# A bag-of-ids two-layer network: one order of the count bursts in all turns, and the last tile's output in three pieces

## The edit

All turns use one list of places, with the four bursts before products 20, 27, 31 and 35; turn 0 follows the same order as the others, and the first tile's bursts of tile 1 each stand one chunk earlier. VectorE, not ScalarE, widens the digits of tile 2. In the last tile the products of the first half of hT are made for three pieces (columns 512 to 624, 0 to 255, 256 to 511; one count bank each) as soon as that half is there, then those of the second half; each piece is added by itself and stored by itself, the middle one issued by ScalarE.

```diff
+LAST_PIECES = ((CUT, CLASSES), (0, CUT // 2), (CUT // 2, CUT))
-FIRST_HI_BEFORE = [26, 29, 34, 39]
-HI_BEFORE = [24, 31, 35, 38]
+HI_BEFORE = [20, 27, 31, 35]
...
-            sp.wait_ge(y_ready, TILES)
-            store(TILES - 1, 0, CUT)
-            sp.wait_ge(y_ready, TILES + 1)
-            store(TILES - 1, CUT, CLASSES)
+            for n in (0, 2):
+                sp.wait_ge(y_ready, TILES + n)
+                store(TILES - 1, *LAST_PIECES[n])
...
-                    if n == 0 and t > 1:
-                        dve.wait_ge(digits_ready, t - 1)
+                    if n == 0 and t > 2:
+                        dve.wait_ge(digits_ready, t - 2)
...
-            cut(1, wrap_psum, id_psum, low_psum, id_psum)
...
-            for n in range(len(BLOCKS)):
-                one_hot(1, n)
-            cut_past_gpsimd(2)
+            for t in range(1, 3):
+
+                cut(t, wrap_psum, id_psum, low_psum, id_psum)
+                dve.wait_ge(vec_chain, 3 * t + 3)
+                widen(nc.vector.tensor_copy, lows, low_psum, t).then_inc(lows_first, 1)
+                dve.wait_ge(digits_int, t + 1)
+                widen(nc.vector.tensor_copy, highs, id_psum, t).then_inc(highs_first, 1)
+                dve.wait_ge(lows_first, t + 1)
+                dve.wait_ge(highs_first, t + 1)
+                if t == 1:
+                    for n in range(len(BLOCKS)):
+                        one_hot(1, n)
             dve.wait_ge(small_landed, 3 * 16)
             for t in range(TILES - 1):
 
-                if t == 0:
-                    add_halves(t)
                 if t + 2 < TILES:
                     one_hot(t + 2, 0)
-                if t > 0:
-                    add_halves(t)
+                add_halves(t)
...
-            for part, (lo, hi) in enumerate(BANKS_OF_CLASSES):
-                dve.wait_ge(fin_ready, TILES + part)
-                nc.vector.tensor_tensor(y[:, 1, lo:hi], fin_last[:, lo:hi], b2_s[:, lo:hi], ALU.add)\
+            for n, (lo, hi) in enumerate(LAST_PIECES):
+                dve.wait_ge(fin_ready, TILES + n)
+                nc.vector.tensor_tensor(y[:, 1, lo:hi], counts[:, n, 0:hi - lo], b2_s[:, lo:hi], ALU.add)\
...
+                    if t == TILES - 1 and c == 0:
+                        last.then_inc(hT_half_ready, 1)
...
-            widen_tile(2)
             act.wait_ge(small_landed, 3 * 16)
             for t in range(TILES):
                 take_high(t)
-                if t == 0:
-                    take_hT(t)
...
-                    if burst == 0 and t > 0:
+                    if burst == 0:
                         take_hT(t)
...
+            lo, hi = LAST_PIECES[1]
+            act.wait_ge(y_ready, TILES + 1)
+            nc.scalar.dma_start(out[rows_of(TILES - 1), lo:hi], y[:, 1, lo:hi]).then_inc(y_stored[1], 16)
...
             for c in range(6):
                 first_tile(c)
+            count(1, 0)
             first_tile(9)
-            count(1, 0)
+            count(1, 1)
             first_tile(6)
-            count(1, 1)
+            count(1, 2)
             first_tile(7)
-            count(1, 2)
-            first_tile(8, range(0, 2))
             count(1, 3)
-            first_tile(8, range(2, 4), last_one=True)
+            first_tile(8, last_one=True)
             pe.wait_ge(small_landed, 3 * 16)
             for t in range(TILES - 2):
                 done = 0
-                if t == 0:
-                    first_layer(t + 1, 0, 16)
-                    transpose_h(t)
-                    first_layer(t + 1, 16, 22)
-                    second_layer(t)
-                    done = 22
-                for n, before in enumerate(FIRST_HI_BEFORE if t == 0 else HI_BEFORE):
+                for n, before in enumerate(HI_BEFORE):
                     first_layer(t + 1, done, before)
                     done = before
-                    if n == 1 and t > 0:
+                    if n == 1:
                         second_layer(t)
                     count(t + 2, n)
-                    if n == 0 and t > 0:
+                    if n == 0:
                         transpose_h(t)
                 first_layer(t + 1, done, HI)
...
-            products(fin, t, 0, 1).then_inc(fin_ready, 1)
+            products(t, 0, 1).then_inc(fin_ready, 1)
+            pe.wait_ge(hT_half_ready, 1)
+            for n in range(len(LAST_PIECES)):
+                last_products(n, 0)
             pe.wait_ge(hT_ready, TILES)
-            for part in range(2):
-                products(fin_last, TILES - 1, part, 0)
-                products(fin_last, TILES - 1, part, 1).then_inc(fin_ready, 1)
+            for n in range(len(LAST_PIECES)):
+                last_products(n, 1).then_inc(fin_ready, 1)
```

More of the change, by code:

```diff
@@ L30 @@
 WHOLE_CHUNKS = [9]
-FIRST_HI_BEFORE = [26, 29, 34, 39]
-HI_BEFORE = [24, 31, 35, 38]
+HI_BEFORE = [20, 27, 31, 35]
 WARM_UP = 14
 KEEP_WARM = 8
-assert len(HI_BEFORE) == len(FIRST_HI_BEFORE) == BURSTS and TILES % 2 == 0
+assert len(HI_BEFORE) == BURSTS and TILES % 2 == 0
 assert CHUNK_HI * CHUNKS == HI and 11 * HI <= BANK
@@ L94, in recommender @@
         fin = ctx.enter_context(nc.psum_tensor("fin", [P, 2 * BANK], f32))
-        fin_last = counts[:, 0:2].rearrange("p x n -> p (x n)")
         hT_psum = [acc[:, half * BANK:half * BANK + D].rearrange("p (c b) -> p c b", c=D_HALVES)
@@ L119, in recommender @@
         hT_in_psum = sem("hT_in_psum")
+        hT_half_ready = sem("hT_half_ready")
         hT_ready = sem("hT_ready")
@@ L155, in _ @@
                 store(t)
-            sp.wait_ge(y_ready, TILES)
-            store(TILES - 1, 0, CUT)
-            sp.wait_ge(y_ready, TILES + 1)
-            store(TILES - 1, CUT, CLASSES)
+            for n in (0, 2):
+                sp.wait_ge(y_ready, TILES + n)
+                store(TILES - 1, *LAST_PIECES[n])
             sp.wait_ge(y_stored[0], 16 * (TILES // 2))
-            sp.wait_ge(y_stored[1], 16 * (TILES // 2 + 1))
+            sp.wait_ge(y_stored[1], 16 * (TILES // 2 + 2))
         @block.gpsimd
@@ L384, in first_layer, with first_tile @@
                     last.then_inc(acc_ready, 1)
-            def first_tile(c, parts=range(CHUNK_HI), last_one=False):
-                for k in range(c * CHUNK_HI + parts[0], c * CHUNK_HI + parts[-1] + 1):
+            def first_tile(c, last_one=False):
+                for k in range(c * CHUNK_HI, (c + 1) * CHUNK_HI):
                     if c in WHOLE_CHUNKS:
@@ L408, in transpose_h, with products, last_products @@
                 last.then_inc(hT_in_psum, 1)
-            def products(to, t, part, c):
+            def products(t, part, c):
                 lo, hi = BANKS_OF_CLASSES[part]
-                return nc.tensor.matmul(to[:, lo:hi], hT[:, t % 2, c, :], w2_s[:, c, lo:hi],
+                return nc.tensor.matmul(fin[:, lo:hi], hT[:, t % 2, c, :], w2_s[:, c, lo:hi],
+                                        start=(c == 0), stop=(c == D_HALVES - 1))
+            def last_products(n, c):
+                lo, hi = LAST_PIECES[n]
+                return nc.tensor.matmul(counts[:, n, 0:hi - lo], hT[:, 1, c, :], w2_s[:, c, lo:hi],
                                         start=(c == 0), stop=(c == D_HALVES - 1))
@@ L420, in second_layer @@
                     for c in range(D_HALVES):
-                        last = products(fin, t, part, c)
+                        last = products(t, part, c)
                 last.then_inc(fin_ready, 1)
@@ L467, in _ @@
             pe.wait_ge(y_ready, TILES - 2)
-            products(fin, t, 1, 0)
-            products(fin, t, 1, 1)
-            products(fin, t, 0, 0)
+            products(t, 1, 0)
+            products(t, 1, 1)
+            products(t, 0, 0)
             transpose_h(TILES - 1)
-            products(fin, t, 0, 1).then_inc(fin_ready, 1)
+            products(t, 0, 1).then_inc(fin_ready, 1)
+            pe.wait_ge(hT_half_ready, 1)
+            for n in range(len(LAST_PIECES)):
+                last_products(n, 0)
             pe.wait_ge(hT_ready, TILES)
-            for part in range(2):
-                products(fin_last, TILES - 1, part, 0)
-                products(fin_last, TILES - 1, part, 1).then_inc(fin_ready, 1)
+            for n in range(len(LAST_PIECES)):
+                last_products(n, 1).then_inc(fin_ready, 1)
 def kernel(r_x, L0_rec_W1, L0_rec_b1, L0_rec_W2, L0_rec_b2):
```

## What the kernel has to compute

```python
B, M, N, D, C = (1024, 100, 5000, 256, 625)
bipr = jnp.zeros((b, n + 1), jnp.float32)
bipr = bipr.at[jnp.arange(b)[:, None], x].set(1.0)
bipr = bipr[:, :-1]
h = bipr @ W1.T + b1
return h @ W2.T + b2
```

## The kernel as it stood

| | before |
|---|---|
| median of 3 runs | 146.22 us (146.16 to 146.53) |
| profiled execution: time, span | 146.37 us, 144.6 us |
| TensorE matmul busy | 135.8 us (94%) |
| VectorE busy | 111.6 us (77%) |
| ScalarE busy | 65.8 us (45%) |
| GpSimd busy | 24.4 us (17%) |
| share of the chain that ended last | TensorE 80%, VectorE 8%, ScalarE 5% |

### Profiler output for the unedited kernel

One profiled execution on the slowest core, in us unless ns is written; L12 is line 12 of the kernel. 1 busy time (PEld: TensorE's weight loads), 2 busy tenths in 40 slices (PEclk: granted clock), 3 DMA queues, 4 the chain that ended last, 5 costly groups with the idle time before them and its releaser, 6 DMA issues.

```text
span 144.6 us, 3408 instructions
## 1 busy us (share of the span) xinstructions
PE 135.8 (94%) x1504; PEld 107.3 (74%) x1504; DVE 111.6 (77%) x103; ACT 65.8 (45%) x144; POOL 24.4 (17%) x17
## 2 busy tenths in 40 slices
PE   5999799989999899989999999989998999989991
PEld 5999688868687677868876786867776887768840
DVE  3999999938999999799977998599949995010032
ACT  3489884790157305670529122940558051820210
POOL 2169999960000000000000000000000000000000
PEclk9999999999999999999999999999999999999998
DMA  3999991000000200020002000200010000200004
GB/s 86 366 297 327 348 352 63 0 5 0 0 5 2 91 5 0 17 76 0 0 0 93 0 0 5 89 0 5 0 59 34 0 0 5 89 0 5 0 6 172
DMA packets 7242, 9.39 MB, mean 65 GB/s; under 512 B 628, under 2 KB 5848, under 8 KB 7228
## 3 DMA queue, kind: packets, MB, share of 16 engines
q1 hardware_dynamic: 7228, 9.17, 19.2%
HBM read 6.61 MB, written 2.56 MB: 63 GB/s over the span
## 4 chain that ended last, share of the span: by engine, by line
PE 80%; DVE 8%; ACT 5%; issue 3%; DMA 1%; DVEq 0%; ACTq 0%
PE acc L380 45%; PE counts L363 14%; PE fin L412 10%; DVE hot L213 7%; PE acc L396 6%; ACT bits L302 5%; PE acc L407 1%; DMA ids_i<-ids 1%; PE counts L412 1%; PE acc L391 1%; DVE y L280 0%; DVE lows L135 0%; DVE ids_i L194 0%; DVE lows_i L192 0%; DVE lows_i L196 0%
## 5 line engine op out<-in xcount | busy, mean ns | idle before, releaser
L213 DVE TENSOR_TENSOR hot<-lows,digit_bank 100x4096 bf16<-100x4096 bf16 (+1 forms) x25 | 72.0, 2879 | 5.3 <-ACT highs L287 5.2
L380 PE MATMUL acc<-w_parts,bits 128*128 128x512 f32 x280 | 72.7, 402 | 3.0 <-ACT bits L302 2.5
L302 ACT ACTIVATE bits<-counts 128x440 fp32r<-128x440 f32 (+1 forms) x96 | 44.6, 544 | 55.2 <-PE counts L363 55.1
L380 PEld LDWEIGHTS acc<-w_parts,bits 128*128 128x128 f32 x280 | 50.0, 188 | 14.7 <-ACT bits L302 5.0
L363 PEld LDWEIGHTS counts<-hot 100*128 100x128 bf16 x1024 | 28.8, 96 | 6.5 <-issue 5.7
L363 PE MATMUL counts<-hot 100*128 100x40 bf16 x1024 | 31.3, 180 | 0.1
L213 DVE TENSOR_TENSOR hot<-highs,digit_bank 100x1280 bf16<-100x1280 bf16 (+1 forms) x25 | 25.1, 1003 | 0.0
L176 POOL TENSOR_TENSOR w_parts<-w_place,w_parts 128x1024 fp32r<-128x1024 f32 x10 | 23.5, 2404 | 6.3 <-ACT w_parts L294 6.3
L412 PE MATMUL fin<-w_s,hT 128*128 128x512 f32 (+1 forms) x56 | 16.4, 432 | 0.0
L225 DVE TENSOR_TENSOR h<-acc,h_high 128x256 f32<-128x256 f32 x8 | 3.4, 421 | 16.7 <-ACT h_high L311 16.7
L412 PEld LDWEIGHTS fin<-w_s,hT 128*128 128x128 f32 x56 | 9.3, 190 | 6.4 <-issue 5.8
(11 more groups left out here) (28 smaller groups left out, 22.7 us busy)
## 6 DMA issues: line engine op xcount, KB each, us to landing
w_place<-w SPq DMA_DIRECT2D x10, 512.0 KB, 10.0
out<-y SPq DMA_DIRECT2D x7, 312.5 KB, 2.4
w_s<-w SPq DMA_DIRECT2D x1, 625.0 KB, 7.9
ids_i<-ids SPq DMA_DIRECT2D x1, 350.0 KB
b_s<-b SPq DMA_DIRECT2D x1, 312.5 KB, 7.5
out<-y SPq DMA_DIRECT2D x1, 256.0 KB, 2.0
out<-y SPq DMA_DIRECT2D x1, 56.5 KB, 1.9
ids_i<-ids SPq DMA_DIRECT2D x1, 50.0 KB
```

The costliest lines, as they stand in the source:

```text
L213: last = nc.vector.tensor_tensor(hot[:, lo:hi, at:at + width].rearrange("m b (v w) -> m b v w", w=2), digits[:, rows, :].unsqueeze(2).broa ...
L302: nc.scalar.activation(bits[:, t % 2, :, lo:hi], counts[:, step % COUNT_SLOTS, 0:(hi - lo) * HI].rearrange("p (b k) -> p k b", k=HI), ACT. ...
L380: last = nc.tensor.matmul(acc[:, half * BANK:(half + 1) * BANK], bits[:, half, k, :], w_parts[:, k].rearrange("p x d -> p (x d)"), start=( ...
```

## On the chip

The edit saved 2.9% of the run time.

The changed kernel takes 141.96 us (median of 4 runs, 141.77 to 142.15) against 146.19 us before (4 runs, 146.16 to 146.53): a ratio of 0.9705, 95% interval 0.9686 to 0.9725. The kernel is 4.2 us faster; the prediction's sum had 3.2 us, and the range ended at 142.3 us.

What follows compares the result with a forecast made beforehand. The prediction took TensorE to bound the kernel, stopping only at turn ends for ScalarE's bits. Gains of 2.5 + 0.4 + 0.5 = 3.4 us, less 0.2 us, turn 146.22 into 143.0 us, range 142.3 to 144.2.

Steps and rivals of the forecast that it cites:

- the prediction's sum: Whole kernel: gains of 2.5 + 0.4 + 0.5 = 3.4 us, less 0.2 us, so 146.22 becomes 143.0 us.
- What bounds the kernel, and that the waits at the turns' ends go: Turn ends: TensorE bounds the kernel, its only gaps are waits for ScalarE's bits; nearly all 2.5 us should go.
- What these waits cost: Ends of six turns: 2.5 us in all; 0.38 us stays open in the turn shown.
- The first product of tile 1 earlier by 0.4 us: Before the first turn: the 0.4 us wait goes, as the first tile's last chunk is whole behind the last burst.
- VectorE has room for earlier bursts: Every turn: one-hot rows are needed 0.7 to 0.9 us earlier; VectorE can, standing idle 1.3 us a turn for ScalarE's digits.
- The end, 0.5 us: Kernel's end: earlier products and a shorter last addition, about 0.45 us, end about 0.5 us sooner; store as long as before.
- the products can start after the first of two hT copies, 0.3 us earlier: Kernel's end: the last tile's products need only the first hT copy to start, 0.3 us earlier.
- The other side, VectorE too late in every turn by 0.6 us, 148.5 us: Earlier bursts: late one-hot blocks cost six turns 0.6 us net each, about 148.5 us; slower by over 0.3%: chance 0.03.
- The 0.2 us that the prediction took off for waits left over: Whole kernel: 0.2 us subtracted from the 3.4 us gain for waits that might remain.

## Afterwards

### Why the prediction was right in its direction and wrong in its size

The main cause of the 4.2 us is that five products instead of two stand between a tile's last count burst and the next tile's first product, so that ScalarE's work on the bits is covered and TensorE no longer stops at a turn's end. With that one place moved back (product 38 instead of 35), all else as in the changed kernel, it took 145.78 us, 3.82 us more than the 141.96 us of the changed one. With the new places alone in the kernel before it took 143.02 us, 3.26 us less than the 146.28 us beside it.

- **What bounds the kernel, and that the waits at the turns' ends go**: right. The idle time for bits in the first layer of tiles 1 to 7, 2.5 us in six turns, is gone from the profile after.
- **What these waits cost**: the step that failed. The prediction took the 2.5 us of idle time in the matmul rows as the gain. Counted from start to start, the stops at the turns' ends cost 5 x 0.67 us in the later turns (a turn went from 15.80 to 15.13 us) and 0.89 us in turn 0, 4.2 us in all. The idle time leaves out two things. The row of the last product before a stop lasts 0.40 us, while in a run of products the next starts after 0.23 us, and the idle time begins only behind the 0.40 us: 0.17 us are hidden. And the first product after a stop is followed after 0.34 us instead of 0.23 us, 0.11 us more. With the 0.38 us that a row shows this makes 0.66 us a turn. The prediction had the figures for most of it. It counted the five new products by their step, 0.24 us each against 1.1 us, but the two old ones by the length of their row, 0.71 us; by the step, 1.1 - 2 x 0.24 = 0.6 us a turn were open, not 0.38 us. The sharpest proof is the kernel with the last burst before product 36: four products of cover, no idle time for the bits in any matmul row of the first layer of tiles 1 to 7, and still 143.14 us, 1.18 us (0.20 us a turn) more than with five. By starts, its restart is 0.10 us late and the first product after it takes 0.10 us more.

The Trainium skill gives a reason of this kind for pipelined products on its page "TensorE: Matmul & The Clock Gate", section "Step-by-step: what each phase is for": the drain of one matmul overlaps the fill of the next, and only a lone one pays for it. The trace agrees in kind: the row of the last product before a stop lasts 0.40 us, and in a run the next starts after 0.23 us. The ends of these rows are modelled, so how long a drain takes is not shown here. The Trainium skill's page "Perfetto Trace Analysis", section "Identifying the Most-Contended Engine", calls matmul busy time no good measure of how close a kernel is to its roofline, because matmuls are pipelined. Here its share was 94% before and 95% after, while the time fell by 2.95%.

- **The first product of tile 1 earlier by 0.4 us**: right in size; it starts at 31.69 instead of 32.06 us, 0.37 us. The stop in front of it is smaller but not gone, though no matmul row shows it any more: the last product before it starts at 31.31 us (31.23 us before), so tile 1 could start at 31.54 us and is 0.15 us late, against 0.60 us before. What it still waits for the profile does not name, and no run tried a fifth product there.
- **VectorE has room for earlier bursts**: right from turn 1 on, where neither the matmul rows nor the weight loads of the bursts wait for one-hot blocks and VectorE still waits 4.9 us for ScalarE's digits (5.2 us before). Wrong in turn 0: there its block for tile 2 starts at 31.02 us, behind the digits of that tile, and the first burst starts at 36.90 us, 0.57 us later than the products before it would have let it (its row shows 0.41 us of idle time). The sum did not have this loss.
- **The end, 0.5 us**: too large. The step that failed is "the products can start after the first of two hT copies, 0.3 us earlier". TensorE had a product of the tile before in hand from 133.95 to 134.81 us, and the last products start 1.08 us after the last transposes instead of 1.10 us. With the old end put back alone they start at the same 134.81 us. What is left is the shorter last addition, 0.43 us for 256 columns (0.45 us was forecast): 0.19 us by the traces. With the old end put back the kernel took 142.22 us, 0.26 us more, which the spread of the runs does not tell from nothing.
- **The other side, VectorE too late in every turn by 0.6 us, 148.5 us**: did not come; only the 0.57 us of turn 0 is of its kind, once and not six times. Its sum was off as well: 146.22 + 6 x 0.6 - 0.5 is 149.3 us.

Put together by the starts of first products: tile 1 starts 0.37 us earlier; turn 0, from there to the start of tile 2, went from 48.18 - 32.06 = 16.12 us to 47.46 - 31.69 = 15.77 us, 0.35 us less; the five turns from there to the start of tile 7 went from 127.19 - 48.18 = 79.01 us to 123.08 - 47.46 = 75.62 us, 3.39 us less; from there to the last transposes it is 0.12 us less (10.77 and 10.65 us), and the end gives 0.19 us. That is 4.4 us, as far as the spans of 144.6 and 140.2 us are apart. The 0.2 us that the prediction took off for waits left over was about a third of the one that came in turn 0.

Rows named here and not shown so far, the first of the kernel before, the others of the kernel after: the last product of the first tile in each, and the first product of tile 7.

```profile
31.23 0.40 PE L396 MATMUL acc<-w_parts,bits 128*128 128x512 f32 x1
...
31.31 0.39 PE L396 MATMUL acc<-w_parts,bits 128*128 128x512 f32 x1
...
123.08 0.39 PE L380 MATMUL acc<-w_parts,bits 128*128 128x512 f32 x1
```

### What to carry to other kernels

Read what a stop of TensorE costs from the starts of its products on both sides of it, or from the period of a turn, not from the idle time of its rows: the row of the last product before the stop reaches beyond the place of its successor (0.40 against 0.23 us here), the first product after the stop is slower (0.34 us here), and a short stop shows no idle at all. Size the cover between producer and consumer in starts as well: what the other engine needs (1.09 us here) lies between the cover of four products (1.00 us) and of five (1.23 us), so it takes five. Before an operand is handed over early, look at what the receiving engine has in hand at that moment; here it was busy until the late operand came, and the early half gained nothing.

### What was not expected of the hardware

A loss of 0.20 us a turn that no matmul row shows as idle, but which the weight loads show as 2.2 us of waits in six turns, nearly double the 1.18 us lost. The first product behind a burst or after a stop is followed only after 0.31 to 0.34 us, the others of a run after about 0.23 us; why is not shown. In the kernel before the true cost of the stops (4.2 us) lies between the two engines' rows in the same way: 2.5 us by the products, 5.0 us by the weight loads.
